# The query-position table as differences to a clipped end, and one score matmul a step, in a three-block language model tower

**Trace summary.** How to read it: one execution, slowest core, us unless ns; L and a number is a source line. 1 busy time by engine, 2 the same in 40 slices (tenths; PEclk the granted TensorE clock), 3 DMA queues, 4 the chain that set the end, 5 groups by cost and what they waited for, 6 DMA issues and landing times. The chain is left out here.

```text
span 1629.4 us, 50456 instructions
## 1 busy us (share of the span) xinstructions
PE 1322.4 (81%) x17148; PEld 1042.5 (64%) x17148; DVE 1138.0 (70%) x2756; ACT 855.6 (53%) x1684; POOL 994.7 (61%) x1014
## 2 busy tenths in 40 slices
PE   5100533489999999999999999999999999959677
PEld 3000311267878888787878878787887877747446
DVE  1779764367777777777777777777777777735663
ACT  0110353156666767666676766666676764422331
POOL 7868132057777677777767777777767776740640
PEclk9999855579999999999999999999999999975685
DMA  3400078989898988989898898989898983112004
GB/s 91 98 4 0 8 196 266 340 245 281 229 297 242 277 260 258 296 236 287 251 285 250 263 277 243 290 244 296 243 274 258 271 276 86 44 42 63 9 1 156
DMA packets 276410, 327.18 MB, mean 201 GB/s; under 512 B 28108, under 2 KB 270604, under 8 KB 271502
## 3 DMA queue, kind: packets, MB, share of 16 engines
q1 hardware_dynamic: 274194, 323.49, 66.7%
q0 software_dynamic: 2048, 1.18, 0.5%
HBM read 174.01 MB, written 150.51 MB: 199 GB/s over the span
## 5 line engine op out<-in xcount | busy, mean ns | idle before, releaser
L1126 POOL TENSOR_TENSOR X<-X,mx 128x512 f32<-128x512 f32 x768 | 793.6, 1040 | 382.1 <-DVE mx L1255 381.6
L1193 ACT ACTIVATE PT<-TU 128x512 f32<-128x512 f32 x768 | 459.0, 598 | 89.4 <-PE TU L1316 64.1
L1316 PE MATMUL TU<-ident,X 128*128 128x128 f32 x3072 | 467.5, 275 | 6.1 <-POOL X L1126 5.4
L1187 ACT ACTIVATE UK<-UP 128x384 f32<-128x384 f32 (+1 forms) x688 | 301.2, 438 | 285.2 <-PE UP L1278 283.8
L1316 PEld LDWEIGHTS TU<-ident,X 128*128 128x128 f32 x3072 | 367.2, 141 | 28.6 <-POOL X L1126 13.7
L1217 DVE TENSOR_TENSOR XQ<-BI,XQ 128x512 f32<-128x512 f32 x480 | 332.0, 692 | 71.8 <-PE BI L1290 27.9
L1255 DVE CUSTOM_DVE_ANT_1 X<-SC,XQ 128x512 f32<-128x512 f32 x384 | 263.0, 686 | 111.0 <-PE SC L1307 101.4
L1255 DVE CUSTOM_DVE_ANT_0 X<-SC,XQ 128x512 f32<-128x512 f32 x384 | 260.5, 685 | 93.4 <-PE SC L1307 89.5
L1290 PE MATMUL BI<-FX,TT 96*128 96x64 bf16 (+1 forms) x4608 | 302.2, 220 | 28.5 <-DVE XQ L1217 23.6
L1307 PE MATMUL SC<-FX,gB 96*128 96x256 bf16 (+2 forms) x1536 | 304.4, 279 | 4.0 <-DMA gB<-gD_scratch 3.9
L1290 PEld LDWEIGHTS BI<-FX,TT 96*128 96x128 bf16 x4608 | 239.4, 107 | 103.2 <-DVE XQ L1217 101.2
(11 more groups left out here) (212 smaller groups left out, 856.3 us busy)
## 6 DMA issues: line engine op xcount, KB each, us to landing
ubD_scratch<-UK SPq DMA_DIRECT2D x192, 384.0 KB, 5.9
XQ<-ubD_scratch SPq DMA_DIRECT2D x192, 384.0 KB, 5.8
ubD_scratch<-UK SPq DMA_DIRECT2D x192, 256.0 KB, 5.1
XQ<-ubD_scratch SPq DMA_DIRECT2D x192, 256.0 KB, 4.6
gB<-gD_scratch SPq DMA_DIRECT2D x96, 192.0 KB
gB<-gD_scratch SPq DMA_DIRECT2D x96, 128.0 KB
gD_scratch<-gparts SPq DMA_DIRECT2D x48, 192.0 KB, 2.9
gB<-gD_scratch SPq DMA_DIRECT2D x96, 64.0 KB
```

What stands on the lines that cost most here:

```text
L1126: pool.tensor_tensor(X[:, s % XR, :], X[:, s % XR, :], mx[:, s % XR:s % XR + 1].to_broadcast([P, S]), ALU.subtract).then_inc(s_sh, 1)
L1187: act.activation(UK[:, v // UG % UR, v % UG, cols], UP[:, cols], ACT.Copy).then_inc(s_uc, 1)
L1193: act.activation(PT[:, u % PR, :], TU[:, u % TB_, :], ACT.Exp, scale=SCALE).then_inc(s_ex, 1)
L1316: mm = pe.transpose(TU[:, u % TB_, jb * P:(jb + 1) * P], X[:, u % XR, jb * P:(jb + 1) * P], ident[:])
```

**Old kernel.**

| what | value |
|---|---|
| time, median of 3 runs (lowest to highest) | 1631.22 us (1628.71 to 1632.6) |
| profiled execution: its time, its span | 1631.26 us, 1629.4 us |
| mean granted TensorE clock | 0.912 of full speed |
| TensorE matmuls, busy share of the span | 81% |
| VectorE / ScalarE / GpSimd, busy share | 70% / 53% / 61% |
| DMA traffic | 327.18 MB, 201 GB/s in the mean |
| `gD` stores | 48 of 192.0 KB each |

**Task.**

```python
q, k, v = heads(x @ Wq + bq), heads(x @ Wk + bk), heads(x @ Wv + bv)
ids = clip(pos[:, None] - pos[None, :], -127, 127) + 127
pos_k = (rel_table @ Wpk + bpk)[ids]          # (S, S, H, 16)
pos_q = (rel_table @ Wpq + bpq)[ids]
scores = einsum('bhid,bhjd->bhij', q, k)
scores += einsum('bhid,ijhd->bhij', q, pos_k)   # key-position term
scores += einsum('ijhd,bhjd->bhij', pos_q, k)   # query-position term
attn = softmax(scores / sqrt(48))
out = einsum('bhij,bhjd->bhid', attn, v) @ Wo + bo
```

**Modification.** The query-position table is kept twice, each as the difference to one of its clipped ends: one copy for query blocks 0 and 1 (pair 0), one for blocks 2 and 3 (pair 1). The constant so taken out goes into `g`. So one `g` now serves the near and the far key blocks of a step, and the score is one matmul of 512 columns in place of two with together 512. The `g` stage has 8 units in place of 16, `gD` and `gB` have half the size, and a load of `gB` half the bytes. The table for one head (`TT`, `TS`) grows from 512 to 1028 columns, and its building and splitting on VectorE from 1284 to 1800 columns for each of two halves.

```diff
@@ -29,18 +29,19 @@
 NPR = 6
 KF = 2 * NPR * NF
 TAB = 516
+TTW = TAB + 512
 SCALE = 1.0 / math.sqrt(3.0 * DH)
 EXP, SLOT = 8, 4
 NS = EXP * SLOT
 HF = D // 8
-GN = 2 * H * 2 * NF
+GN = 2 * H * NF
 UC = 512
 BAND = 3 * P
 KT = 2 * BAND
 UG = 2
 UR = 8
 EPS_LN, EPS_L2 = 1e-5, 1e-6
-HI, HI_NEAR, LO_NEAR, LO = range(4)
+HI, LO = range(2)
 
 
 GROUPS = ((0, 0, 3), (1, 24, 2), (2, 40, 1))
@@ -314,10 +315,10 @@
         K3 = sb("K3", [96, KC, 2, NF])
         KB = sb("KB", [96, KC, HC, 2, NF])
         LQ = sb("LQ", [96, KC, 2, NF])
-        TB = sb("TB", [48, KC, KT + TAB])
-        TR = sb("TR", [48, KC, KT + TAB])
-        TP_ = sb("TP", [48, 3, KC, KT + TAB], BF16)
-        ends = sb("ends", [48, KC, 2])
+        TB = sb("TB", [48, KC, KT + 2 * TAB])
+        TR = sb("TR", [48, KC, 2 * TAB])
+        TP_ = sb("TP", [48, 3, KC, KT + 2 * TAB], BF16)
+        ends = sb("ends", [48, KC, 4])
         zero = sb("zero", [P, P])
         GW = sb("GW", [NF, GN])
         GR = sb("GR", [NF, GN])
@@ -463,23 +464,28 @@
                 step(dve.tensor_copy(low[:, 0:P], low[:, P:P + 1].to_broadcast([48, P])))
                 step(dve.tensor_scalar(high[:, 0:NR], src, ends[:, m, 0:1], None, ALU.subtract))
                 step(dve.tensor_copy(high[:, NR:], high[:, NR - 1:NR].to_broadcast([48, BAND - NR])))
-                src, query = pbank[0:48, 5 + m, 0:NR], TB[:, m, KT:]
-                step(dve.tensor_copy(query[:, 130:130 + NR], src))
-                step(dve.tensor_copy(query[:, 0:130], src[:, 0:1].to_broadcast([48, 130])))
-                step(dve.tensor_copy(query[:, 385:TAB], src[:, NR - 1:NR].to_broadcast([48, TAB - 385])))
-
-            for k, t0 in enumerate((LO_NEAR, HI)):
-                step(dve.tensor_copy(GW[:, k * 192:(k + 1) * 192].rearrange("p (h f t) -> p h f t", h=H, f=NF),
-                                     pbank[0:NF, 0, 0:384].rearrange("p (h t f) -> p h f t", h=H, t=4)[
-                                         :, :, :, t0:t0 + 2]))
+                src = pbank[0:48, 5 + m, 0:NR]
+                step(dve.tensor_copy(ends[:, m, 2:3], src[:, 0:1]))
+                step(dve.tensor_copy(ends[:, m, 3:4], src[:, NR - 1:NR]))
+                for v in range(2):
+                    query = TB[:, m, KT + v * TAB:KT + (v + 1) * TAB]
+                    step(dve.tensor_scalar(query[:, 130:130 + NR], src, ends[:, m, 2 + v:3 + v], None, ALU.subtract))
+                    step(dve.tensor_copy(query[:, 0:130], query[:, 130:131].to_broadcast([48, 130])))
+                    step(dve.tensor_copy(query[:, 385:TAB], query[:, 384:385].to_broadcast([48, TAB - 385])))
+
+            for k, t in enumerate((LO, HI)):
+                step(dve.tensor_copy(GW[:, k * 96:(k + 1) * 96].rearrange("p (h f) -> p h f", h=H),
+                                     pbank[0:NF, 0, 0:192].rearrange("p (h t f) -> p h t f", h=H, t=2)[:, :, t, :]))
             step(dve.tensor_copy(WO[0:H * NF, :], pbank[0:H * NF, 1, 0:D]))
 
-            for src, rest, parts, name in ((TB[:], TR, TP_, "tables"), (GW[:], GR, GP, "gparts")):
+            for src, rest, parts, name in ((TB[:, :, 0:KT], TR[:, :, 0:KT], TP_[:, :, :, 0:KT], None),
+                                            (TB[:, :, KT:], TR[:], TP_[:, :, :, KT:], "tables"),
+                                            (GW[:], GR[:], GP[:], "gparts")):
                 step(dve.tensor_copy(parts[:, 0], src))
-                step(dve.tensor_tensor(rest[:], src, parts[:, 0], ALU.subtract))
-                step(dve.tensor_copy(parts[:, 1], rest[:]))
-                step(dve.tensor_tensor(rest[:], rest[:], parts[:, 1], ALU.subtract))
-                step(dve.tensor_copy(parts[:, 2], rest[:]), name)
+                step(dve.tensor_tensor(rest, src, parts[:, 0], ALU.subtract))
+                step(dve.tensor_copy(parts[:, 1], rest))
+                step(dve.tensor_tensor(rest, rest, parts[:, 1], ALU.subtract))
+                step(dve.tensor_copy(parts[:, 2], rest), name)
 
 
             n = [0]
@@ -686,14 +692,13 @@
                     pe.matmul(pbank[0:48, 3 + 2 * k + m, 0:NR], WB[:, k, m].rearrange("p h f -> p (h f)"),
                               RT[:, k, m, :], start=True, stop=True, skip_group_check=True)
             for m in range(KC):
-                for t, e, near in ((HI, 0, False), (HI_NEAR, 0, True), (LO_NEAR, 1, True), (LO, 1, False)):
-                    out = pbank[0:NF, 0, 0:384].rearrange("p (h t f) -> p h t f", h=H, t=4)[
+                for t in (HI, LO):
+                    out = pbank[0:NF, 0, 0:192].rearrange("p (h t f) -> p h t f", h=H, t=2)[
                         :, m * HC:(m + 1) * HC, t, :]
-                    pe.matmul(out, WT[:, 0, m, :], KB[:, m, :, e, :], start=True, stop=near,
+                    pe.matmul(out, WT[:, 0, m, :], KB[:, m, :, t, :], start=True, stop=False,
                               skip_group_check=True)
-                    if not near:
-                        pe.matmul(out, LQ[:, m, e, :], WB[:, 1, m], start=False, stop=True,
-                                  skip_group_check=True)
+                    pe.matmul(out, LQ[:, m, t, :], WB[:, 1, m], start=False, stop=True,
+                              skip_group_check=True)
             for c in range(KC):
                 mm = pe.matmul(pbank[0:H * NF, 1, 0:D], VB[:, c].rearrange("k h f -> k (h f)"), Wo[:, c, :],
                                start=(c == 0), stop=(c == KC - 1), skip_group_check=True)
@@ -747,8 +752,8 @@
     for u in range(2):
         for part, r0, n in GROUPS:
             at = u * NPR * NF + r0
-            sp.dma_start(tile[at:at + n * NF], dram["tabD"][bass.ds(h * NF, NF), part, 1 - u:513 - u].rearrange(
-                "f (a c) -> f a c", a=1).to_broadcast([NF, n, 512])).then_inc(done, 16)
+            sp.dma_start(tile[at:at + n * NF], dram["tabD"][bass.ds(h * NF, NF), part, 1 - u:1 - u + TTW].rearrange(
+                "f (a c) -> f a c", a=1).to_broadcast([NF, n, TTW])).then_inc(done, 16)
 
 
 def load_key_tables(sp, dram, keep):
@@ -765,7 +770,7 @@
 
 
     GB = 2
-    UNITS = 2 * B // GB
+    UNITS = B // GB
     U = 4
     with ExitStack() as ctx:
         gps = ctx.enter_context(nc.psum_tensor("gps", [96, U, IB, GB * P], F32))
@@ -785,10 +790,10 @@
             def product(u, k, g):
                 pe.wait_ge(s_rest, u + 1)
                 for i in range(IB):
-                    at = (0 if i < IB // 2 else 192) + 96 * (k % 2)
+                    at = 0 if i < IB // 2 else 96
                     mm = pe.matmul(gps[:, k, i], GS[0:KF, at:at + 96],
                                    FX[0:KF, :].rearrange("k (b i p) -> k b i p", b=B, i=IB)[
-                                       :, bass.ds(g * (U // 2 * GB) + k // 2 * GB, GB), i, :], start=True, stop=True)
+                                       :, bass.ds(g * (U * GB) + k * GB, GB), i, :], start=True, stop=True)
                 mm.then_inc(s_mm, 1)
 
             batches(pe, U, [(0, product)], UNITS)
@@ -834,7 +839,7 @@
         @block.sync
         def _(sp):
             def store(u, k, g):
-                rows = dram["gD"].rearrange("s i h c t b p -> (h c t) s i (b p)")[(k % 2) * 96:(k % 2 + 1) * 96]
+                rows = dram["gD"].rearrange("s i h c b p -> (h c) s i (b p)")
                 for part in range(3):
                     if part < 2:
                         sp.wait_ge((s_hi, s_mid)[part], u + 1)
@@ -843,7 +848,7 @@
                         sp.sem_inc(s_go, 1)
                         sp.wait_ge(s_low[1], u + (U + 1))
                     sp.sem_inc(s_go, 1)
-                    sp.dma_start(rows[:, part, :, bass.ds(g * (U // 2 * GB * P) + k // 2 * GB * P, GB * P)],
+                    sp.dma_start(rows[:, part, :, bass.ds(g * (U * GB * P) + k * GB * P, GB * P)],
                                  parts[:, k, part]).then_inc(s_st[k], 16)
 
             load_query_tables(sp, dram, keep["TT"], keep["s_tt"], 0)
@@ -880,8 +885,8 @@
 
         ident, FX, FZ = keep["ident"], keep["FX"], keep["FZ"]
         TT, TK = keep["TT"], keep["TK"]
-        TS = sb("TS", [KF, 512], BF16)
-        gB = sb("gB", [KF, 2, 2, B * P], BF16)
+        TS = sb("TS", [KF, TTW], BF16)
+        gB = sb("gB", [KF, 2, B * P], BF16)
         XQ = sb("XQ", [P, 2 * B * BP + 2 * P])
         UK = sb("UK", [P, UR, UG, BAND])
         X = sb("X", [P, XR, S])
@@ -998,9 +1003,9 @@
                 for u in range(2):
                     for part, r0, n in GROUPS:
                         at = u * NPR * NF + r0
-                        sp.dma_start(gB[at:at + n * NF, ib % 2].rearrange("r t n -> r (t n)"),
-                                     dram["gD"][part, ib, h].rearrange("c (a t) b p -> c a (t b p)", a=1
-                                     ).to_broadcast([NF, n, 2 * B * P])).then_inc(s_g[ib % 2], 16)
+                        sp.dma_start(gB[at:at + n * NF, ib % 2],
+                                     dram["gD"][part, ib, h].rearrange("c (a b) p -> c a (b p)", a=1
```

(20 more changed lines are left out.)

**Forecast.** The prediction took TensorE to bound the attention loop, with the stages ahead of it running one after another. It summed -18 (`g` stage) - 8 (score matmul) - 2 (`gB` loads) = -28 us to 1603 us, 8 times in 10 between 1588 and 1615.

**Outcome.** Change in run time: -0.87%.

The changed kernel takes 1617.28 us (median of 4 runs, 1614.71 to 1620.47) against 1631.91 us before: a ratio of 0.9913, with a 95% interval from 0.9889 to 0.9937. It is 14.6 us faster (10 to 18 us by the interval), about half of the 28 us of the forecast. The profiled executions have spans of 1629.4 and 1612.7 us.

The account below looks back on a forecast made before the run.

Parts of the forecast that it names:

- The large term: Stage computing `g`, ahead of the attention loop: halving from 16 units to 8 saves 8 x 2.29 = 18 us in full.
- the score matmul that is dropped: Attention loop: one matmul and weight load fewer in each of 768 steps saves about 0.01 us a step, some 8 us.
- TensorE bounds every step: Attention loop: bound by TensorE, busy 397.0 of 400 us, while VectorE, ScalarE and GpSimd have slack.
- the wider table copy: GpSimd's table copy, once a head: it doubles but lies off the path, with no time in the sum.
- the stage's wait ahead of its fifth unit: Stage computing `g`: the wait before 223.67 us, behind the table loads, stays.
- its list of ways to be slower: Table loads still bind the `g` stage, VectorE overruns its idle time, GpSimd's copy delays transposes: about 1640 us; slower 0.03.
- The loads of `g` in the loop: Halved `gB` loads relieve the DMA, which doesn't bound the loop; worth an estimated 2 us in the loop's start-up.
- VectorE's added work on the tables: Ahead of the loop: splitting and building the table adds some 6.5 us, fitting in VectorE's 9.37 us wait for gathered angles.

**Why the prediction was half right.**

The forecast was 28 us less, and 14.6 us were measured: 1617.28 us, just above the stated range of 1588 to 1615. The large term was right. Two steps failed: 8 us were given to the score matmul that is dropped, from the belief that TensorE bounds every step, and the wider table copy was put at nothing.

**The main cause: the halved `g` stage.** The change made the kernel 14.6 us faster (1617.28 against 1631.91 us) because the stage ahead of the attention loop multiplies, splits and stores half as much. The prediction gave this stage -18 us, from eight units of 2.29 us. That was right: the key-position copies that follow the stage start at 241.3 in place of 259.0 us, 17.7 us earlier, and the stage's wait ahead of its fifth unit stayed (8.63 us against 8.13), as was said; the prediction put it down to the table loads, the profile names a store of `g`, and no run separates the two. With the stage's work done twice, and all else as after the change, the kernel took 1632.19 us, as long as before the change.

**The term that was not there: 8 us for one score matmul fewer.** The prediction read 0.23 us from the score to the next matmul with two matmuls, reckoned 0.22 for one of 512 columns, and multiplied the difference by 768 steps. The difference lay within the last digit of the rows and depends on where the step was taken; its own basis, 0.17 us for 384 columns, gives 0.227 for 512. Over the heads 1 to 9 the median distance is 0.235 us before and 0.234 after. With the score split again into two matmuls of 256 columns the kernel took 1617.3 us, the same as with one. A score costs its columns, and those the change did not touch. The Trainium skill, page "TensorE: Matmul & The Clock Gate", section "Back-to-back issue gap", gives for a warm engine a gap of N/2.4 + 2.5 ns between isolated matmuls, which it sets apart from a stream of weight loads and matmuls such as this one; by it one matmul fewer would save 2.5 ns a step, an estimate of 2 us in 768 steps. The trace's 1 ns and the unchanged time of the split score agree with a figure so small and can't tell it from nothing.

**The step behind that term: that TensorE bounds every step.** A busy share of 99% in the loop was read as a bound. With only half of the score's columns the kernel took 1582.01 us, 35 us less, where 768 steps of 0.11 us would have been 84. The steps with the weighted values and the ones after them took the 0.107 us in full; two of four steps did not move (1.415 and 1.423 us). There the round through the one bank of the query-position term sets the time: its matmuls, VectorE's addition of 0.69 us, then the next matmuls. The share is so high because a matmul's record outlasts the next one's start: the score's lasts 0.39 us, and the next matmul starts after 0.22, so short waits are covered. TensorE's idle time showed mostly at its weight loads: in the loop before, these waited 80.6 us for VectorE's addition at the query-position line.

**The term that was left out: the table copy on GpSimd.** The prediction called the copy "off the path" and gave no reason; that a longer copy delays the transposes stood only in its list of ways to be slower. This is what happens, once a head. GpSimd's subtraction of the maximum stands behind the copy, and TensorE's transposes wait for it. The copy of 1028 columns takes 1.04 us in place of 0.61, the transposes start 0.79 us after their score matmul in place of 0.36, and that step takes 2.40 us in place of 1.96. Eleven heads make 11 x 0.44 = 4.8 us. With the copy cut back to 512 columns, and its load as wide as after the change, the wait is gone and the kernel took 1611.5 us, 5.8 us less. VectorE's cast of the inverted sums is held too (1.45 us in place of 1.02), but it is not what lengthens this step: with half of the score's columns the cast took 0.72 us, and the step 2.62, its transposes waiting 0.53 us for the subtraction. Whether VectorE's delay alone would have cost as much one step later, no run separates.

**The loads of `g` in the loop.** The prediction said that the DMA doesn't bound the loop, and gave the halved loads 2 us in the loop's start-up. There nothing is shown: the start-up took 75.4 us before, 74.7 after, and 75.5 to 76.4 in the four other kernels with the halved loads. In the loop of the kernel before, TensorE waited for such a load at six places, and in none of the five traces with halved loads. Five of these waits made 2.9 us of steps, which by luck hid most of the copy's 4.8 us: in the two traces the loop grew by 1.9 us alone. One trace of the kernel before shows this, and no run isolates it.

**Small terms.** VectorE's added work on the tables was put at 6.5 us and took 6.2, inside its wait for the last angles; the `g` stage's first copy started at 208.47 us before and after.

**The sum.** Forecast: -18 - 8 - 2 = -28 us. By the terms as measured: -17.7 for the `g` stage, nothing for the score matmul, 0 to -0.7 for the start-up, -2.9 for the waits for `g` in the loop, +4.8 to +5.8 for the table copy, that is -14.8 to -16.5 us. The spans of the two traces differ by 16.7 us, the medians by 14.6, with an interval of 10 to 18.

**What to carry to other kernels.**

Count what a change takes from a matmul stream in columns, not in instructions: with the columns unchanged, 768 matmuls and weight loads fewer were worth nothing that could be measured. A busy share near 100% does not make an engine the bound in every step; compare the start-to-start lengths of the steps by kind, and see which of them a change could move. A copy on an engine with idle time can still hold up another engine: look at what stands behind it on its own engine, and at who waits for that.

**What the runs showed of the hardware.**

VectorE's cast of 128x64 float32 to bfloat16 took 0.196 us at the end of the loop, when GpSimd was idle, and 0.67, 1.02 or 1.45 us beside GpSimd's operations, in these cases ending 0.05 us after GpSimd's subtraction. The reciprocal of the same size took 0.55 us beside the copy and without it. The Trainium skill, page "SBUF — State Buffer", section "Who interferes with whom", says that VectorE's casts in a two-port mode and GpSimd contend for a shared port pair, that the first to issue has it for its whole instruction, and that the other is blocked. The cast's durations agree with that; whether it ran in that mode, no trace shows.

Whether a waiting cast gets its turn between two GpSimd operations differs from kernel to kernel. In the changed kernel the cast was issued at 739.98 us during the copy (739.34 to 740.38) and did not run between the copy and the subtraction behind it, but ended after both. With half of the score's columns it was issued 0.61 us ahead of the copy's end in place of 0.40, and ended 0.11 us after the copy, 0.72 us in all; there the next VectorE operation, a subtraction of the same size that takes 0.22 us otherwise, was held for 0.94 us, until GpSimd's subtraction had ended. What decides it, no run shows.
